# Sorting edges into four destination groups in the message stage of a graph network

**Profile.** The page is one execution under the profiler, slowest core; times in us unless marked ns, Lnnn a source line. Parts: engine busy times, 40 slices in busy tenths (PEclk is TensorE's granted clock), DMA queues, the critical chain, the costliest instruction groups (busy, mean ns, idle before and its releaser), DMA issues.

```text
span 1331.9 us, 18527 instructions
## 1 busy us (share of the span) xinstructions
PE 1217.2 (91%) x6234; PEld 1062.8 (80%) x6234; DVE 873.6 (66%) x1320; ACT 613.0 (46%) x705; POOL 415.8 (31%) x396
## 2 busy tenths in 40 slices
PE   6789998999999989999988997999899899999896
PEld 3468977667699777676877987997899899999885
DVE  7995625999754269997734535432775688888555
ACT  2244324777633257775332334322333465565431
POOL 3420001889700029895000000000000367777200
PEclk9999998999999989999998978989999899999998
DMA  6327527333055273330421510330455755555240
GB/s 197 116 87 260 165 73 235 96 95 95 0 168 188 78 207 95 95 95 29 153 75 41 166 48 1 110 116 1 133 189 159 246 155 150 160 152 156 65 143 24
DMA packets 51917, 160.36 MB, mean 120 GB/s; under 512 B 6114, under 2 KB 8880, under 8 KB 51728
## 3 DMA queue, kind: packets, MB, share of 16 engines
q1 hardware_dynamic: 41392, 116.57, 29.4%
q0 software_dynamic: 7968, 36.97, 9.3%
q10 hardware_dynamic: 2496, 5.97, 1.2%
HBM read 150.05 MB, written 7.86 MB: 119 GB/s over the span
## 4 chain that ended last, share of the span: by engine, by line
PE 75%; DVE 9%; ACT 4%; DMA 4%; issue 3%; POOL 2%; SPq 1%; ACTq 0%; POOLq 0%; DVEq 0%
PE ps L1396 32%; PE ps L1557 11%; PE ps L1545 6%; PE ps L1701 6%; PE ps L1689 5%; PE ps L1655 4%; PE ps L1456 3%; PE ps L1609 2%; PE ps L1529 2%; DMA G<-hA_rows,src_col 2%; DMA G<-in_L_gnn_query_embs 1%; PE ps L1446 1%; PE ps L1596 1%; DVE G L1094 1%; PE ps L1631 1%
## 5 line engine op out<-in xcount | busy, mean ns | idle before, releaser
L942 DVE TENSOR_TENSOR wlo<-raw,whi 128x1536 fp32r<-128x1536 f32 x108 | 189.4, 1758 | 168.4 <-ACT whi L672 167.7
L672 ACT ACTIVATE whi<-raw 128x1536 fp32r<-128x1536 f32 x108 | 160.4, 1487 | 215.3 <-PE ps L1396 199.6
L1094 DVE TENSOR_TENSOR G<-ps,G 128x768 f32<-128x768 f32 x256 | 241.5, 957 | 22.9 <-ACT ps L788 10.8
L585 POOL TENSOR_TENSOR raw<-G 128x768 f32<-128x768 f32 x128 | 233.2, 1823 | 61.4 <-DVE G L1094 32.5
L788 ACT ACTIVATE ps<-ps 128x768 f32<-128x768 f32 x256 | 203.2, 795 | 61.6 <-PE ps L1545 61.3
L1545 PE MATMUL ps<-R 128*128 128x384 f32 x512 | 205.0, 484 | 12.0 <-DVE G L1094 6.5
L1557 PE MATMUL ps<-raw,cst 128*128 128x384 f32 x512 | 208.0, 490 | 2.7 <-ACT raw L782 1.4
L1396 PE MATMUL ps<-whi,thi 128*128 128x384 f32 x672 | 173.9, 340 | 17.0 <-DVE tlo L956 9.4
L1396 PE MATMUL ps<-whi,tlo 128*128 128x384 f32 x672 | 172.6, 338 | 0.0
L1396 PE MATMUL ps<-wlo,thi 128*128 128x384 f32 x672 | 172.5, 337 | 0.0
L1545 PEld LDWEIGHTS ps<-R 128*128 128x128 f32 x512 | 98.5, 196 | 82.9 <-issue 12.5
(11 more groups left out here) (166 smaller groups left out, 1524.6 us busy)
## 6 DMA issues: line engine op xcount, KB each, us to landing
raw<-in_weights SPq DMA_DIRECT2D x108, 768.0 KB, 4.4
G<-in_L_gnn_query_embs SPq DMA_DIRECT2D x64, 192.0 KB, 4.9
R<-qg_parts SPq DMA_DIRECT2D x32, 192.0 KB, 3.7
R<-hg_parts SPq DMA_DIRECT2D x24, 192.0 KB, 3.0
G<-in_edges POOLq DMA_DIRECT2D x22, 192.0 KB, 3.6
G<-in_edge_attr_T SPq DMA_DIRECT2D x22, 147.0 KB
G<-in_query_T SPq DMA_DIRECT2D x2, 768.0 KB, 5.1
qg_parts<-R ACTq DMA_DIRECT2D x2, 768.0 KB, 7.0
```

The costliest lines, as they stand in the source:

```text
L585: pool.tensor_tensor(psumm[:, s], prod[:, k % 4, 0], prod[:, k % 4, 1], ALU.add).then_inc(sum_done[s], 1)
L672: act.activation(whi[:, p % PIECES], raw[:, p % PIECES], ACT.Copy).then_inc(w_hi, 1)
L942: dve.tensor_tensor(wlo[:, p % PIECES], raw[:, p % PIECES], whi[:, p % PIECES], ALU.subtract).then_inc(w_lo, 1)
L1094: dve.tensor_tensor(two(prod[:, k % 4, a]), slot(k, a), two(qrep[:, s, a]), ALU.mult).then_inc(mul_done[turn_of(k, a)[0]], 1)
```

**Timings so far.**

| what | value |
|---|---|
| median time of 3 runs | 1326.11 us |
| the profiled execution | 1333.62 us, span 1331.9 us |
| TensorE busy in the span | 1217.2 us (91%) |
| VectorE, ScalarE, GpSimd busy | 66%, 46%, 31% |
| edge stage, 1052 to 1252 us | 200 us |
| first and last gather matmul start (L1689) | 1052.8 and 1246.2 us |

**Task.**

```python
h = take(x @ W_type, node_types) + b_type[node_types]
m = relu(concat([h[row], h[col]]) @ msg_W1 + msg_b1) @ msg_W2 + msg_b2
ew = sigmoid(relu(edge_attr @ edge_W1 + edge_b1) @ edge_W2 + edge_b2)
m = m * ew
agg = segment_sum(m, col, num_segments=n)          # row = src, col = dst
agg = relu(agg @ agg_W1 + agg_b1) @ agg_W2 + agg_b2
h = (h + agg) @ out_W + out_b
```

**Change tried.** While the attention layers run, the kernel sorts the edges into four groups by destination, 64 nodes each. It counts each group's edges per partition by a scan and over partitions by two small matmuls, works out each edge's slot, and writes source, destination, weight and group-local destination of each edge to that slot of a table in DRAM, by 66 indirect DMAs. Groups are filled up to whole tiles, at most 69 in all. The table is read back into SBUF, and its last column is copied to a list of its own. An edge tile now has destinations of one group only. In `hB` the 64 high rows of a group and its 64 low rows share the 128 partitions, which two cross-partition copies per node block bring together, so that one one-hot gathers both. The scatter goes to one block of 128 nodes, as a plain fp32 product. TensorE reads the group of each tile from packed words into a register. GpSimd's copies are gone, index loads go to SyncE, and all loops are unrolled.

```diff
+            def gather(n, q):
+                m = n % 2
+                pe.wait_ge(ohg_here, n + 1)
+                if n >= 2:
+                    pe.wait_ge(gsum_here, n - 1)
+                for h in range(2):
+                    ins = pe.matmul(ps[:, other + 2 * m + h, 0:HALF], ohg[:, n % (2 * GROUP)], hB[:, bass.ds(q, 1), h * HALF:(h + 1) * HALF],
+                                    start=True, stop=True)
                 ins.then_inc(gat_done, 1)
-                for t in range(NT):
-                    for part in range(2):
-                        for h in range(2):
-                            ins = pe.matmul(place(t, h), ohs[:, q, t * P:(t + 1) * P], msg[:, m, part, h * HALF:(h + 1) * HALF + 2 * h],
-                                            start=first and part == 0, stop=last and part == 1)
+            def scatter(n, q):
+                pe.wait_ge(m32_here, n + 1)
+                hot = ohs[:, n % (2 * GROUP)].bitcast(F32)
+                for h in range(2):
+                    w = HALF + 2 * h
+                    ins = pe.matmul(ps[:, bass.ds((q >> 1) * 2 + (4 * (j % 2) + h), 1), 0:w], hot, m32[:, n % 2, h * HALF:h * HALF + w],
+                                    start=False, stop=False, skip_group_check=True)
+                ins.then_inc(scat_done, 1)
...
+            def quarter_of(n):
+                return pe.snap((packed[n // PER_WORD] >> (2 * (n % PER_WORD))) & 3, min_val=0, max_val=QUARTERS - 1)
...
+            def message(n):
+                act.wait_ge(gsum_here, n + 1)
+                if n >= 2:
+                    act.wait_ge(scat_done, n - 1)
+                act.activation(m32[:, n % 2], gsum[:, n % 2], ACT.Relu, scale=slots[:, n, 2:3]).then_inc(m32_here, 1)
...
+            def onehots(n):
+                dve.tensor_scalar(ohg[:, n % (2 * GROUP)], ixe[:, n // GROUP % 2, k * P:(k + 1) * P], node_q, None, ALU.is_equal)
+                dve.tensor_scalar(ohs[:, n % (2 * GROUP)], iota[:, 0:P], slots[:, n, 1:2], None, ALU.is_equal).then_inc(ohg_here, 1)
...
+            def gather_sources(n):
+                if n >= AHEAD:
+                    pool.wait_ge(gsum_here, n - AHEAD + 1)
+                of = bass.IndirectOffsetOnAxis(ap=slots_i[:, n, 0:1], axis=0)
+                pool.indirect_dma_start(hA[:, n % AHEAD], None, d["hA"], of).then_inc(hA_here[n % AHEAD], 16)
...
+                if name == "rgat1":
+                    for e in range(TILES):
+                        to = bass.IndirectOffsetOnAxis(ap=pos_i[:, e:e + 1], axis=0)
+                        pool.indirect_dma_start(d["slots"], to, slots[:, e], None).then_inc(slots_sent, 16)
...
+            act.wait_ge(slots_sent, 16 * TILES)
+            act.dma_start(slots, d["slots"].rearrange("(t p) c -> p t c", p=P)).then_inc(slots_here, 16)
+            act.dma_start(d["slot_dst"][0:NS * P], d["slots"][:, 3:4], allow_slow_non_contiguous=True).then_inc(dst_here, 16)
...
+            for t in range(NT):
+                act.wait_ge(hB_low_here, t + 1)
+                for u in range(2):
+                    there = slice((1 - u) * QN, (2 - u) * QN)
+                    act.dma_start(hB[there, 2 * t + u].bitcast(F32), hB_low[u * QN:(u + 1) * QN, t].bitcast(F32)).then_inc(hB_here, 16)
```

More of the change, by code:

```diff
@@ L47 @@
 HEADS1 = 4
+QUARTERS = 4
+QN = N // QUARTERS
+NS = TILES + QUARTERS - 1
+GROUPS = -(-NS // GROUP)
+FIELDS = 4
+PER_WORD = 11
+WORDS = 7
+ROUND = float(2 ** 23)
 SLOPE = 0.2
@@ L66, in attention_jobs @@
         jobs += [f"{name}.row{h + 1}"] * (h + 1 < heads) + [f"{name}.pt{h}", f"{name}.sum{h}"]
-    return jobs
+    return jobs + ["ranks"] * (name == "gat1")
 ATT = {"gat1": (1, 1), "gat2": (1, 1), "rgat1": (NREL, HEADS1), "rgat2": (NREL, 1)}
@@ L102, in readers @@
         return (True, False)
-    if ".sum" in name or name in ("countrow", "msg2", "agg2", "out", "a.al", "b.al"):
+    if ".sum" in name or name in ("ranks", "countrow", "msg2", "agg2", "out", "a.al", "b.al"):
         return (False, True)
@@ L124 @@
 C_LOW = C_TYPE + 1
-C_END = C_LOW + 1
+C_NODEQ = C_LOW + 1
+C_END = C_NODEQ + 1
 CODES = NREL * N
@@ L149, in constants @@
     c[:, C_TYPE] = p % 64 - TYPE_ROW
+    c[:, C_NODEQ] = p % QN
     return c
@@ L186, in build @@
         type_id = cst[:, C_TYPE - C_ID:C_LOW - C_ID]
-        low_rows = cst[:, C_LOW - C_ID:C_END - C_ID]
+        low_rows = cst[:, C_LOW - C_ID:C_NODEQ - C_ID]
+        node_q = cst[:, C_NODEQ - C_ID:C_END - C_ID]
         codes = sb("codes", [P, CODES + N], BF16)
@@ L204, in build @@
         att = sb("att", [P, len(ATT), KB, ATTVEC])
-        src_col = sb("src_col", [P, AHEAD], I32)
+        bk = sb("bk", [P, 3, QUARTERS])
+        words = sb("words", [P, WORDS], I32)
         R = sb("R", [P, 11528], F32R)
@@ L230, in build @@
         mhi, mlo = r(0, 2, KB, N), r(3072, 2, KB, N)
[L231 to L235, removed]
+        hB = r(0, QUARTERS, D)
+        hB_low = r(3072, NT, D)
+        ohg = r(4608, 2 * GROUP, P)
+        ohs = r(5376, 2 * GROUP, P)
+        nothing = r(6144, P)
         half_bias = r(7168, D)
@@ L259, in build @@
         brow = g(9216, D)
-        m32 = g(0, 2, D)
-        ixe = G[:, 1536:1536 + 2 * GROUP * P].bitcast(I32).rearrange("p (s e) -> p s e", s=2)
-        gsum = g(2304, 2, D)
+        planes, scan = g(9984, QUARTERS, TILES), g(10248, QUARTERS, TILES)
+        quarter, pos, upper = g(10512, TILES), g(10578, TILES), g(10644, TILES)
+        pos_i = upper.bitcast(I32)
+        tile_q = g(9984, WORDS * PER_WORD)
+        rank, cum = g(10710, 2, QUARTERS), g(10718, QUARTERS)
+        late_codes = codes[:, 0:2 * NS * FIELDS]
+        slots = late_codes.bitcast(F32).rearrange("p (t c) -> p t c", c=FIELDS)
+        slots_i = late_codes.bitcast(I32).rearrange("p (t c) -> p t c", c=FIELDS)
+        late_cst = codes[:, 768 - 2 * WORDS * PER_WORD:1024].bitcast(F32)
+        powers, earlier = late_cst[:, 0:WORDS * PER_WORD], late_cst[:, WORDS * PER_WORD:]
+        m32 = g(0, 2, D + 2)
+        ixe = g(1540, 2, GROUP * P)
+        gsum = g(2308, 2, D + 2)
         hA = g(8448, AHEAD, D)
@@ L348, in build @@
         hA_stored = sem("hA_stored")
-        src_set = sem("src_set")
+        pad_here = sem("pad_here")
+        late_cst_here = sem("late_cst_here")
+        planes_here = sem("planes_here")
+        pos_here = sem("pos_here")
+        slots_sent = sem("slots_sent")
+        slots_here = sem("slots_here")
+        dst_here = sem("dst_here")
+        hB_low_here = sem("hB_low_here")
+        hB_here = sem("hB_here")
+        nothing_set = sem("nothing_set")
         hA_here = [sem(f"hA_here{s}") for s in range(AHEAD)]
-        ew_split = sem("ew_split")
         ohg_here = sem("ohg_here")
@@ L355, in build @@
         m32_here = sem("m32_here")
-        sew_here = sem("sew_here")
-        msg_here = sem("msg_here")
         scat_done = sem("scat_done")
@@ L524, in _, with load_indices @@
             gate_reload(1)
-            weights(unit("gat1.0"), len(UNITS))
+            weights(unit("gat1.0"), unit("msgB"))
+            def load_indices(n):
+                if n >= 2:
+                    sp.wait_ge(ohg_here, GROUP * (n - 1))
+                dst = d["slot_dst"].rearrange("e o -> o e")[:, n * GROUP * P:(n + 1) * GROUP * P]
+                sp.dma_start(ixe[:, n % 2], dst.to_broadcast([P, GROUP * P])).then_inc(ixe_here[n % 2], 16)
+            wait_taken(sp, "rgat2.sum0")
+            sp.wait_ge(dst_here, 16)
+            for n in range(2):
+                load_indices(n)
+            weights(unit("msgB"), unit("agg1"))
+            for n in range(2, GROUPS):
+                load_indices(n)
+            weights(unit("agg1"), len(UNITS))
             ready(sp, "out")
@@ L594, in _ @@
                 pool.dma_start(brow, d["bias_" + name].rearrange("(o f) -> o f", o=1).to_broadcast([P, D])).then_inc(brow_here, 16)
+                if name == "rgat1":
+                    pool.wait_ge(pad_here, 16)
+                    pool.wait_ge(pos_here, 1)
+                    for e in range(TILES):
+                        to = bass.IndirectOffsetOnAxis(ap=pos_i[:, e:e + 1], axis=0)
+                        pool.indirect_dma_start(d["slots"], to, slots[:, e], None).then_inc(slots_sent, 16)
                 if name in ("gat2", "rgat2"):
@@ L604, in _ @@
             pool.dma_start(d["hA"].rearrange("(t p) f -> p t f", p=P), tmp[:]).then_inc(hA_stored, 16)
[L606 to L638, removed]
@@ L640, in _ @@
-            for s in range(2):
-                load_indices(0, s)
-            pool.wait_ge(hA_stored, 16)
[L643 to L650, removed]
+            def gather_sources(n):
[3 more added lines that the diff above has]
+                pool.indirect_dma_start(hA[:, n % AHEAD], None, d["hA"], of).then_inc(hA_here[n % AHEAD], 16)
@@ L653, in _ @@
+            pool.wait_ge(slots_here, 16)
+            pool.wait_ge(hA_stored, 16)
+            for n in range(NS):
+                gather_sources(n)
         @block.scalar
@@ L700, in _ @@
```

(212 more changed lines are left out.)

**Forecast.** The prediction took TensorE to bound the edge stage, with other limits close behind. From 1326 us it took off 62 for the edge loop and gave back 12 for loop start, preparation and small transfers: 1276 us, range 1248 to 1308.

**Effect.** Change in run time: -2.8%.

The kernel after the change takes 1289.0 us (median of 4 runs, 1287.37 to 1292.32) beside 1328.26 us before: 0.9721 of the time, 95% interval 0.9693 to 0.9749, or 39 us less.

A forecast was written before the change was run, and what follows sets the result against it.

The forecast's parts named there:

- What is saved is TensorE's work: Edge stage: TensorE is the limit; its matmuls for a tile fall from 2.82 us to 0.35 + 1.31 = 1.66 us.
- The ring of three buffers: Edge loop: a gather's 4.0 us landing, the addition and a signal, with three buffers, make about 1.75 us for a tile.
- Four limits this close won't overlap perfectly: Edge loop: close limits of several engines and the gathers overlap imperfectly, so 2.0 us is taken for each tile.
- The DMA engines: Edge loop: gather transfers, 53% of the DMA engines at 3 us for a tile, would be over 90% at 1.66 us.
- The feared 7 us of landing: Strongest way to no gain: gathers land after 7 us instead of 4, making 2.8 us for a tile.
- The start of the loop: Before the first gather: moving the low halves across partitions gives back about 4 us.
- Preparation in the attention layers: Attention layers: working out the edges' ranks and places, mostly under matmuls, gives back 4 us.
- Small transfers: Slot table: its small transfers compete with weights and give back 4 us; in the no-gain case, 20 us more.
- the 138 forecast: Edge loop: 69 tiles at 2.0 us each take 138 us instead of 200, 62 us saved.

**Why the prediction was right, and where luck helped it.**

The forecast was 1276 us in a range of 1248 to 1308; the time is 1289.0. The direction and the main mechanism were right. The kernel is faster because TensorE does 1.64 us of matmuls for an edge tile instead of 2.82, and the edge loop, from first gather to next stage, fell from 203.8 to 153.7 us; it fell no further because three buffers for the gathered source rows hold a tile at 2.17 us.

- **What is saved is TensorE's work: right, and it is the main cause of the gain.** Forecast was that a tile's matmuls fall from 2.82 us to 0.35 + 1.31 = 1.66 us, the fp32 product being priced at 0.66 us by the last attention sum. Measured where nothing held TensorE up: 0.35 + 1.29 = 1.64 us. With the gather products issued four times over, so that a tile had its old number of gather matmuls, the kernel took 1331.6 us instead of 1289.0, and the kernel before 1325.7: the gain is gone although all that the other engines save was kept. Its loop took 192.6 us, so 39 of the 50 us come with the matmuls and some 11 with the rest. A page of the Trainium skill, "FP8 and Floating Point Precision", says that true fp32 takes four passes through the array; the trace agrees roughly, 0.65 us beside 0.176 us for an fp32r product of about the same 384 columns.

- **The ring of three buffers: named, but sized too small; this is the term that failed.** In the ring a gather lands, VectorE adds its rows, and only then can the freed buffer's next gather be issued. The prediction put landing, addition and a signal at 5.25 us for three tiles, 1.75 us for one, from the 4.0 us that a gather took to land before. After the change landing takes 4.7 us in the median (4.9 in the turn read here), a comparison of 0.28 us stands ahead of VectorE's addition, and the turn is some 6.5 us, 2.17 us for a tile. So the ring alone, not TensorE, set the new time of the loop. With six buffers and nothing else changed the kernel took 1256.9 us: the ring held back 32 us, and of the 82 us that the loop saves with six buffers (121.4 us instead of 203.8) only 50 were gained.

- **"Four limits this close won't overlap perfectly": wrong.** This was the reason given for taking 2.0 us rather than 1.75. It was a margin for something that did not happen, and it made up for more than half of what the ring had been sized too small: 2.0 came close to the measured 2.17 by luck. With 1.75 the loop would have been forecast 17 us shorter. With six buffers the four overlap: TensorE is busy 95.00 of 95 us with VectorE at 78 of 95 and the DMA engines at 0.86. Nor does working out a tile's group in registers show in the 1.64 us.

- **The DMA engines: sized too high, and no limit.** At TensorE's pace the gathers' transfers alone were forecast to fill over 90% of the DMA engines, scaled from 53% before. Measured with six buffers: 69% for the gathers' queue, 0.86 with all other transfers, at 284 GB/s. The 53% had held GpSimd's index loads too (3.7 of 28.1 MB), which the change moved to another queue; that explains a part only, the rest is open. The feared 7 us of landing did not come: 4.8 us in the median, with a longest of 8.6. Leaving out all but the first three gathers gave 1258.8 us, no better than six buffers.

- **The start of the loop: 4 us forecast, 10.8 measured, and only a hidden part was priced.** The 4 us were for the copies that move the low halves across partitions. These land by 1053.6 us, 3.5 us after the last subtraction, but TensorE still loads the seven words that hold the tiles' groups, one after another, until 1055.7; the loads were not in the forecast. With copies and loads both taken out of the way, in one run, the gap fell by 5.5 us. The rest is work on half the partitions, which takes as long per instruction as on all of them (ScalarE 0.81 us for 64 rows, 0.82 for 128), and four opening matmuls.

- **Preparation in the attention layers: 4 us forecast, 3.4 measured, in another place.** The many small VectorE steps that place the edges stand in the chain for 6 us (692.8 to 698.8 us), but beside a product of 12.8 us, and lengthen nothing: from `gat2`'s transposed rows to `rgat1` it is 44.0 us before and after. What cost is on TensorE, where two small matmuls for the ranks now come ahead of ten filler matmuls, which only keep the engine busy. Before, the fillers started at once and ended while VectorE still made the rows; after, they wait 2.03 us until VectorE has made these rows and then run 2.88 us in the chain. The other 0.5 us are the transposes behind them.

- **Small transfers: 4 us forecast, none seen on the chain.** The products of the six node types take 77.8 us before and 76.7 after.

So the loop came out 12 us longer than the 138 forecast (29 for the ring, less 17 of margin), the start 7 us longer, preparation 0.6 and small transfers 4 shorter: some 14 us in all. By the medians the kernel saved 39 us where 50 had been forecast, 11 short; the other 2 of the 13 us between 1276 and 1289 are the kernel before, whose median was 2 us higher in the later runs. The 3 us between 14 and 11 weren't traced; all the rest of the program was 3.3 us shorter in the execution profiled after.

**What to carry to other kernels.**

When a change makes one engine's work for a tile shorter, price every loop through the buffers anew: signal, landing, the consumer's queue ahead of it and the consumer itself, divided by the number of buffers; here 6.5 us over three buffers, 2.17 us for a tile, was above TensorE's 1.64 us, and the memory that the change itself set free would have held three more. Here seven register loads in TensorE's queue ran one after another for 5.4 us, and the first matmul behind them started only then; such loads belong where the engine waits anyway. And a piece that starts after a wait doesn't show the engine's own time in a series: 1.9 us was put together from such pieces where 1.64 was true.

**What was not expected of the hardware.**

- Copying one 4-byte field out of a table of 16-byte rows, 34.5 KB in all, took 42.5 us to land. The DMA engines were occupied meanwhile (137% of the time of 16, by their packets) but moved next to nothing. DMA after the change, 907 to 935 us:

```profile
DMA packets 16949, 0.17 MB, mean 6 GB/s; under 512 B 16949, under 2 KB 16949, under 8 KB 16949
q10 hardware_dynamic: 16949, 0.17, 137.4%
...
G<-in_L_gnn_msg_b POOLq DMA_DIRECT2D x1, 384.0 KB, 20.4
...
slot_dst<-slots ACTq DMA_DIRECT2D x1, 34.5 KB, 42.5
```

  Three row loads of GpSimd issued meanwhile took 20 to 23 us; before, without this copy, the same three took 4.0 to 4.9. It cost the chain nothing here: SyncE issued no load of weights from 890 to 940 us, and the products behind it took no longer than before. "DMA: Bandwidth & Descriptors" of the Trainium skill, under Specifications, asks for transfers of 512 bytes and more, below which the engine reads, modifies and writes; that this is the reason here no run shows, but the time agrees with its warning.
- VectorE can read 64 partitions and write its result to the other 64 in the same 0.98 us (four pieces in 3.92 us with and without the shift), so the cross-partition copies weren't needed.
- Seven register loads of one word on TensorE's queue have records of 0.3 us (one of 0.9) but start 0.8 us apart (1050.3 to 1055.1 us), with 0.15 us of register work behind each.
